# One PSUM ring of three bank pairs, a new order on GpSimd, and a later last projection in a decoder layer

**Profiler page.** The page is one execution under the profiler, slowest core; times in us unless marked ns, Lnnn a source line. Parts: engine busy times, 40 slices in busy tenths (PEclk is TensorE's granted clock), DMA queues, the critical chain, the costliest instruction groups (busy, mean ns, idle before and its releaser), DMA issues.

```text
span 280.5 us, 6893 instructions
## 1 busy us (share of the span) xinstructions
PE 205.8 (73%) x2490; PEld 130.2 (46%) x2490; DVE 183.3 (65%) x490; ACT 127.3 (45%) x257; POOL 132.6 (47%) x275
## 2 busy tenths in 40 slices
PE   1884759478887758787777769986979679666692
PEld 1542433345655536355444546654757445233240
DVE  2698151644368996577698595786585588746763
ACT  1140110223656644465565654663566725602363
POOL 4316762142456751754674863641242135822476
PEclk9999595955769986799999995998899999959599
DMA  6537999603631878057575684572000000000011
GB/s 191 132 104 251 199 350 240 154 9 113 116 115 28 207 157 182 9 152 188 116 190 156 138 198 123 117 188 45 4 1 6 2 4 19 20 19 19 0 39 37
DMA packets 24342, 30.42 MB, mean 108 GB/s; under 512 B 3213, under 2 KB 22262, under 8 KB 22774
## 3 DMA queue, kind: packets, MB, share of 16 engines
q1 hardware_dynamic: 23654, 28.95, 41.2%
q10 hardware_dynamic: 656, 1.05, 1.8%
HBM read 16.00 MB, written 13.63 MB: 106 GB/s over the span
## 4 chain that ended last, share of the span: by engine, by line
PE 35%; DVE 27%; issue 14%; POOL 11%; DMA 6%; ACT 3%; SPq 1%; ACTq 0%; POOLq 0%; DVEq 0%
DVE smax L921 14%; PE ps_single L546 6%; DVE xh L882 6%; PE ps_pair L498 6%; PE ps_x L578 5%; PE ps_single L529 3%; PE ps_pair L531 3%; DMA qst<-scratch 2%; DMA scratch<-part 2%; PE ps_pair L510 2%; PE ps_pair L445 2%; PE ps_pair L462 2%; POOL two L1075 2%; POOL rest L1054 2%; PE ps_pair L562 2%
## 5 line engine op out<-in xcount | busy, mean ns | idle before, releaser
L921 DVE TENSOR_REDUCE smax<-ps_single 128x4 f32<-128x512 f32 x128 | 82.3, 684 | 32.9 <-PE ps_single L546 31.8
L740 ACT ACTIVATE probs<-ps_pair 128x1024 f32<-128x1024 f32 x64 | 65.4, 1024 | 28.0 <-PE ps_pair L562 27.4
L546 PE MATMUL ps_single<-kst,qst 48*128 48x128 bf16 x512 | 28.7, 237 | 30.2 <-DVE smax L921 26.8
L578 PE MATMUL ps_x<-probs,vpad 128*32 128x128 f32 x1024 | 38.1, 294 | 1.6 <-ACT att_t L756 1.6
L546 PEld LDWEIGHTS ps_single<-kst,qst 48*128 48x128 bf16 x512 | 17.6, 101 | 44.9 <-DVE smax L921 34.7
L1111 POOL CAST shift<-smax 128x16 bf16<-128x16 f32 x32 | 6.3, 196 | 55.7 <-DVE smax L921 55.5
L578 PEld LDWEIGHTS ps_x<-probs,vpad 128*32 128x32 f32 x1024 | 28.6, 117 | 6.4 <-ACT probs L740 1.9
L562 PE MATMUL ps_pair<-qst,kst 50*128 50x128 bf16 x512 | 27.6, 230 | 0.0
L498 PE MATMUL ps_pair<-xt,wt 128*128 128x512 f32 x32 | 20.9, 806 | 4.4 <-ACT xt L672 4.4
L882 DVE TENSOR_SCALAR xh<-hid,moments,rstd 128x128 f32<-128x128 f32 x48 | 22.1, 521 | 3.1 <-POOL rstd L1019 3.1
L529 PE MATMUL ps_single<-experts_s,vself 128*128 128x512 f32 x32 | 18.8, 673 | 5.1 <-DVE acc L910 5.1
(11 more groups left out here) (120 smaller groups left out, 342.7 us busy)
## 6 DMA issues: line engine op xcount, KB each, us to landing
scratch<-part SPq DMA_DIRECT2D x16, 384.0 KB, 3.0
kst<-scratch SPq DMA_DIRECT2D x16, 384.0 KB, 5.9
qst<-scratch SPq DMA_DIRECT2D x14, 384.0 KB, 6.2
scratch<-part SPq DMA_DIRECT2D x16, 256.0 KB, 3.2
scratch<-part SPq DMA_DIRECT2D x16, 128.0 KB, 2.8
qst<-shift_t SPq DMA_DIRECT2D x64, 4.0 KB
out<-hid SPq DMA_DIRECT2D x8, 128.0 KB, 1.8
hid<-in_x SPq DMA_DIRECT2D x1, 768.0 KB, 6.0
```

Source lines behind the costliest of these rows:

```text
L546: ins = pe.matmul(ps_single[(at + a) % 2][:, N * p:N * p + N], qst[rows, ring, GB * half + p, cols], kst[rows, ring, GB * half + p, cols], ...
L578: last = pe.matmul(ps_x[32 * j:32 * j + 32, N * a:N * a + N], vpad[u % 2][:, 4 * a + j, 32 * s:32 * s + 32], probs[u % 2][:, j // 2, a, (2 ...
L740: nc.scalar.activation(probs[u % 2][:, half, :, :, :].rearrange("m a p n -> m (a p n)"), ps[:, :, :].rearrange("m k n -> m (k n)"), ACT.Ex ...
L921: nc.vector.tensor_reduce(smax[u % 2][:, a, GB * half:GB * half + GB], ps[:, :].rearrange("n (p m) -> n p m", p=GB), AX.X, ALU.max).then_i ...
```

**Starting point.**

| what | value |
| --- | --- |
| median of 3 runs | 281.12 us (278.13 to 284.37) |
| the profiled execution | 282.52 us, span 280.5 us |
| mean granted TensorE clock | 0.872 of full speed |
| busy: TensorE, VectorE, ScalarE, GpSimd | 205.8, 183.3, 127.3, 132.6 us |
| chain that ended last: TensorE, VectorE, issue, GpSimd, DMA | 35%, 27%, 14%, 11%, 6% |

**Reference program.**

```python
x = x + self_attention(layernorm(x))        # 16 heads of 8, rotary q and k, softmax
x = x + cross_attention(layernorm(x), ctx)  # 16 heads of 8, biases, output projection
x = x + moe(layernorm(x))                   # 8 experts of 128x128, top 2 by softmax of the router
```

**Patch.** The two PSUM rings become one ring of three pairs, used by scores, shifted scores and projections in one order. Scores take a whole pair per half, so two maxima of 128x512 become one of 128x2x512. An expert's eight products take one pair, freed by two readers. On GpSimd, the step's residual add and its shift come ahead of the add and split work of the LATE table. The fourth group's self-attention projections leave the prologue and go into steps -3 to 0; the context's first two groups move from steps -3 to 0 into steps 1 to 6. Stores are written one step later in the table, and loads mostly one step later too. The norm of the third stage, the router and the first experts move one to two steps earlier. In the prologue, ScalarE issues the store of tile 1 in place of its load.

```diff
 MID = {
-    -3: (("context_x", 0),),
-    -2: (("context_k", 0), ("context_x", 1)),
-    -1: (("context_v", 0), ("context_k", 1)),
-    0: (("context_v", 1),),
-    1: (("offset", 0),),
-    2: (("context_x", 2),),
-    7: (("xh", CROSS, 0),),
+    -3: (("self_x", 3),),
+    -2: (("self_k", 3),),
+    -1: (("self_q", 3),),
+    0: (("self_v", 3),),
+    1: (("context_x", 0),),
+    2: (("context_k", 0),),
+    3: (("context_v", 0),),
+    4: (("context_x", 1),),
+    5: (("context_k", 1),),
+    6: (("context_v", 1),),
+    7: (("xh", CROSS, 0), ("offset", 0)),
...
 LATE = {
...
-    9: (("split_a", 9),),
-    10: (("split_b", 9), ("store", 9), ("moments", CROSS, 1)),
-    11: (("root", CROSS, 1), ("load", 9), ("split_a", 10)),
-    12: (("split_b", 10), ("store", 10)),
...
+    9: (("load", 8), ("split_a", 9)),
+    10: (("split_b", 9), ("moments", CROSS, 1)),
+    11: (("root", CROSS, 1), ("store", 9), ("split_a", 10)),
+    12: (("load", 9), ("split_b", 10)),
...
-    22: (("split_b", 15), ("store", 15)),
-    23: (("load", 15), ("moments", FFN, 0)),
...
+    22: (("load", 14), ("split_b", 15), ("moments", FFN, 0)),
+    23: (("root", FFN, 0), ("store", 15)),
+    24: (("load", 15),),
...
-        ps_single = [stack.enter_context(nc.psum_tensor(f"ps_single{n}", [128, 512], F32)) for n in range(2)]
-        ps_pair = [stack.enter_context(nc.psum_tensor(f"ps_pair{n}", [128, 2, 512], F32)) for n in range(2)]
+        ps_ring = [stack.enter_context(nc.psum_tensor(f"ps_ring{n}", [128, 2, 512], F32)) for n in range(PLACES)]
...
+            def place(*fill):
+
+                at = ring_at[fill]
+                if at >= PLACES:
+                    for reader in READERS[order[at - PLACES][0]]:
+                        read_by(pe, reader, at - PLACES)
+                return ps_ring[at % PLACES]
...
             def scores(u, half):
...
-                at = single_at["scores", u, half, 0]
-                free_single(at - 2)
-                free_single(at - 1)
+                ps = place("scores", u, half)
...
+            def maxima(u, half):
+
+                ps = place("scores", u, half)
+                if half == 0:
                     need(dve, shift_done, u - 1)
-                nc.vector.tensor_reduce(smax[u % 2][:, a, GB * half:GB * half + GB], ps[:, :].rearrange("n (p m) -> n p m", p=GB),
-                                        AX.X, ALU.max).then_inc(single_free["dve"], 1)
+                nc.vector.tensor_reduce(smax[u % 2][:, :, GB * half:GB * half + GB], ps[:, :, :].rearrange("n a (p m) -> n a p m", p=GB),
+                                        AX.X, ALU.max).then_inc(ring_free["dve"], 1)
...
                 for work in LATE.get(t, ()):
-                    if work[0] != "expert":
+                    if work[0] == "root":
                         extra(*work)
...
-                for work in MID.get(t, ()) + LATE.get(t, ()):
-                    if work[0] == "expert":
+                for work in LATE.get(t, ()):
+                    if work[0] != "root":
                         extra(*work)
```

More of the change, by code:

```diff
@@ L75 @@
     -2: (("split_a", 5),),
[L76 to L80, removed]
-    4: (("load", 6), ("split_a", 7)),
[L82 to L85, removed]
-    9: (("split_a", 9),),
-    10: (("split_b", 9), ("store", 9), ("moments", CROSS, 1)),
@@ L98 @@
-    21: (("load", 14), ("split_a", 15)),
-    22: (("split_b", 15), ("store", 15)),
-    23: (("load", 15), ("moments", FFN, 0)),
[L101 to L107, removed]
+    -1: (("split_b", 5),),
+    0: (("store", 5), ("add", 6)),
+    1: (("load", 5), ("split_a", 6)),
@@ new lines @@
+    2: (("split_b", 6),),
+    3: (("store", 6), ("add", 7)),
+    4: (("load", 6), ("split_a", 7)),
+    5: (("split_b", 7),),
+    6: (("store", 7), ("split_a", 8), ("moments", CROSS, 0)),
+    7: (("root", CROSS, 0), ("load", 7), ("split_b", 8)),
+    8: (("store", 8),),
+    9: (("load", 8), ("split_a", 9)),
+    10: (("split_b", 9), ("moments", CROSS, 1)),
+    11: (("root", CROSS, 1), ("store", 9), ("split_a", 10)),
+    12: (("load", 9), ("split_b", 10)),
+    13: (("store", 10), ("split_a", 11)),
@@ new lines @@
+    14: (("load", 10), ("split_b", 11), ("moments", CROSS, 2)),
+    15: (("root", CROSS, 2), ("store", 11), ("split_a", 12)),
+    16: (("load", 11), ("split_b", 12)),
+    17: (("store", 12), ("split_a", 13)),
+    18: (("load", 12), ("split_b", 13), ("moments", CROSS, 3)),
+    19: (("root", CROSS, 3), ("store", 13), ("split_a", 14)),
+    20: (("load", 13), ("split_b", 14)),
+    21: (("store", 14), ("split_a", 15)),
+    22: (("load", 14), ("split_b", 15), ("moments", FFN, 0)),
+    23: (("root", FFN, 0), ("store", 15)),
@@ L108 @@
+    24: (("load", 15),),
+    26: (("moments", FFN, 1),),
+    27: (("root", FFN, 1),),
+    28: (("logits", 1),),
+    29: (("route_max", 0), ("route_first", 0)),
+    30: (("route_second", 0), ("route_gates", 0), ("moments", FFN, 2), ("expert", 0)),
+    31: (("root", FFN, 2), ("expert", 1)),
+    32: (("ffn_x", 2), ("expert", 2)),
     33: (("logits", 2), ("expert", 3)),
-    34: (("expert", 5),),
-    35: (("moments", FFN, 3), ("root", FFN, 3), ("expert", 6), ("xh", FFN, 3)),
-    36: (("ffn_x", 3), ("expert", 7)),
@@ L112 @@
-    37: (("logits", 3), ("route_max", 1)),
+    34: (("moments", FFN, 3), ("expert", 4)),
+    35: (("root", FFN, 3), ("xh", FFN, 3), ("expert", 5)),
+    36: (("ffn_x", 3), ("expert", 6)),
+    37: (("logits", 3), ("expert", 7), ("route_max", 1)),
     38: (("route_first", 1),),
@@ L116, with ring_order @@
 FIRST, LAST = -AHEAD, 32 + B - 1
[L119 to L122, removed]
+READERS = {"self_x": ("act",), "self_v": ("act",), "self_k": ("dve",), "self_q": ("dve",), "cross_x": ("act",), "cross_q": ("act",),
+           "context_x": ("act",), "context_k": ("act",), "context_v": ("act",), "offset": ("act",), "ffn_x": ("act",),
+           "logits": ("act",), "expert": ("act", "dve"), "scores": ("dve",), "shifted": ("act",)}
+PLACES = 3
+BEFORE = [(k, g) for g in range(NG - 1) for k in ("self_x", "self_k", "self_q", "self_v")]
 XT_USES = [w for w in BEFORE if w[0] == "self_x"] + [
-    w for t in range(FIRST, LAST + 1) for table in (MID, LATE) for w in table.get(t, ()) if w[0] in ("cross_x", "context_x")]
+    w for t in range(FIRST, LAST + 1) for table in (MID, LATE) for w in table.get(t, ()) if w[0] in ("self_x", "cross_x", "context_x")]
 XT_LAST = {"self_x": "self_v", "cross_x": "cross_q", "context_x": "context_v"}
[L129 to L145, removed]
+def ring_order():
+    fills = list(BEFORE)
     for t in range(FIRST, LAST + 1):
@@ L148, in ring_places @@
             if 0 <= t + AHEAD < U:
-                for a in range(2):
-                    fill(single, single_reader, ("scores", t + AHEAD, half, a), "dve")
+                fills.append(("scores", t + AHEAD, half))
             if half == 1:
-                for work in MID.get(t, ()):
-                    extra(work)
+                fills += [w for w in MID.get(t, ()) if w[0] in READERS]
             if 0 <= t < U:
[L155 to L158, removed]
+                fills.append(("shifted", t, half))
+        fills += [w for w in LATE.get(t, ()) if w[0] in READERS]
+    return fills
 def build(nc, x, ctx_in, wq1, wk1, wv1, wq2, bq2, wk2, bk2, wv2, bv2, wo2, bo2, router, experts,
@@ L168, in sem @@
             return stack.enter_context(nc.semaphore(name))
-        ps_single = [stack.enter_context(nc.psum_tensor(f"ps_single{n}", [128, 512], F32)) for n in range(2)]
-        ps_pair = [stack.enter_context(nc.psum_tensor(f"ps_pair{n}", [128, 2, 512], F32)) for n in range(2)]
+        ps_ring = [stack.enter_context(nc.psum_tensor(f"ps_ring{n}", [128, 2, 512], F32)) for n in range(PLACES)]
         ps_x = stack.enter_context(nc.psum_tensor("ps_x", [128, 512], F32))
         ps_y = stack.enter_context(nc.psum_tensor("ps_y", [128, 512], F32))
-        single_at, pair_at, single_reader, pair_reader = ring_places()
+        order = ring_order()
+        ring_at = {fill: n for n, fill in enumerate(order)}
         constants_s = sb("constants_s", [128, 5, 128])
@@ L243, in build @@
             sem(n) for n in ("ones_done", "wide_done", "ident_done", "minus_done", "pool_const", "w_ps", "w_sb"))
-        single_full, pair_full = sem("single_full"), sem("pair_full")
-        single_free = {e: sem(f"single_free_{e}") for e in ("act", "dve")}
-        pair_free = {e: sem(f"pair_free_{e}") for e in ("act", "dve")}
+        ring_full = sem("ring_full")
+        ring_free = {e: sem(f"ring_free_{e}") for e in ("act", "dve")}
         stat_done, moments_done, rvar_done, rstd_done, xh_done, rope_fast, rope_done = (
@@ L310, in full_of, with read_by, read, written @@
             return context_full[g % 2] if kind == "context_k" else full[(n if n < 2 * NG else g) % 2]
[L312 to L334, removed]
+        def read_by(eng, reader, at):
+            eng.wait_ge(ring_free[reader], sum(reader in READERS[fill[0]] for fill in order[:at + 1]))
```

(139 more changed lines are left out.)

121 lines of the change are left out of this document (49 added, 72 removed).

**Estimate beforehand.** The prediction took the loop to be bound by a hand-over between TensorE's scores and VectorE's reductions, not by one engine. Its terms, -12 - 5 - 2 + 15, came to about -4 us: 277 us, range 265 to 289.

**Effect.** Run time went up by 8.7%.

The changed kernel takes 305.33 us (median of 4 runs, 300.97 to 306.64); the kernel before took 282.62 us beside it (278.13 to 284.37). The ratio is 1.087, with a 95% interval of 1.061 to 1.112: slower. In the profiled executions the span grew from 280.5 to 303.7 us and the mean granted TensorE clock fell from 0.872 to 0.817.

What follows compares the result with a forecast made beforehand.

Steps and rivals of the forecast that it cites:

- the strongest way to a slower time: In the loop: removing the two waits returns only 3 us, four load stalls win, about 286 us; slower by over 2%: 0.29.
- The stall: At four group changes TensorE waits some 4 us for late cross-query loads: 16 us, one old wait given back, net +15.
- the hand-over of scores to VectorE: In the loop, removing this wait and the shift's wait saves 0.3 to 0.5 us per step, about 30 steps: 12 us.
- The shift ahead of the splits: In split steps, GpSimd's shift no longer waits behind a split after the reductions; its gain is within the 12 us.
- The last projection out of the prologue: Last group's projection leaves the prologue, about 10 us with transposes and copies; work refills the first steps, so 5 us credited.
- The router and the first experts a step earlier: The router's work starts a step earlier, saving 2 us.

**Why the prediction was wrong.**

It forecast 277 us with a range of 265 to 289, and the kernel took 305.3. It had the right mechanism on the losing side, and called it the strongest way to a slower time, but sized it at about half and set it against gains that the loop did not give.

The main cause is where the change puts the transfers of the cross-attention tiles: each query tile is stored one step later and loaded only in the step just before its first scores. TensorE, which works in order, then stands still at the head of steps 13, 17, 21 and 25 until the load has landed, 6.6, 4.7, 6.0 and 3.3 us, and the step behind each stall runs at a granted clock of about 0.5. Those eight steps together took 29.5 us more. Moved alone into the old kernel, these late transfers of the four query tiles made it 302.6 us (ratio 1.090); put back in the changed kernel together with the key tiles' transfers they took it from 305.3 to 286.2 us, and with GpSimd's old order as well to 278.9 us. The query tiles' transfers put back without the key tiles' left it at 297.6 us: three of the four stores then stood behind the late load of a key tile, and their last parts took 5.1 to 6.5 us to land, in place of 2.7 to 3.3 with the key tiles' transfers put back as well.

- **The stall was to cost about 4 us at each of four group changes, 16 us, with about 1 us of that given back: mis-sized, at 15 us against 29.5.** The way was right: the load was to land 9.4 us after the start of its step, and steps 12, 16 and 20 lasted 10.3, 10.2 and 10.1 us. Step 24 lasted 12.4 us, as its load went out 5.7 us into the step and not 3.2. So the four steps grew by 21.1 us. And the clock was put at nothing: after each stall the next step ran at a granted clock of about 0.5 and took 6.7 to 7.8 us in place of 4.6 to 6.0, 8.4 us more over the four.
- **The loop was taken to be bound by the hand-over of scores to VectorE, so that the ring and the earlier shift would give 0.3 to 0.5 us in each of some 30 steps, 12 us: this step failed.** Outside the eight steps around the group changes, the loop from step -3 to 28 went from 119.1 to 117.3 us, 1.9 us less. TensorE's wait of the scores for VectorE's reductions did go, from 26.8 to 6.1 us (who waits for whom: us, times, longest; before, then after):

```profile
PE ps_single L546 <- DVE smax L921: 26.8, 36, 2.4
PE ps_ring L508 <- DVE smax L861: 6.1, 5, 1.8
```

But steps 22, 23 and 27, with the same 70 matmuls each in both kernels, took 11.8 us together before and after. In step 23 TensorE was busy for 3.42 of 3.89 us before and for 3.50 of 4.06 after, so a gain of 0.3 to 0.5 us would have needed nearly all the idle time that it had. VectorE's wait for scores, from which the gain was taken, was 31.8 us before and is 31.2 with the late transfers and GpSimd's order put back. A wait that one engine shows was counted as time that could be had. No run changes the ring alone, so what it gives or costs by itself is not shown.

- **The shift ahead of the splits was counted as a gain only.** It does shorten steps with a split: step 10 took 3.65 us in the changed kernel and 7.06 before. Two profiles with the transfers put back that differ only in it are 8.7 us apart outside the steps around the group changes. But the split then ends behind the next step's shift, the store behind that, and the load behind the store. With the transfers put back and the shift first, the kernel takes 286.2 us, with the splits first 278.9 us.
- **The last projection out of the prologue was to give 5 us: right in kind, its size open.** The loop begins 10.9 us sooner, but a part is paid back: steps -3 to 6, which took the work on, went from 46.3 to 49.8 us, and with only the late transfers moved into the old kernel they took 41.7 us. By the start of step 7 the changed kernel is 7.3 us ahead of the kernel before, and 2.0 us ahead of that run.
- **The router and the first experts a step earlier were to give 2 us: wrong sign.** Steps 29 to 31 took 6.1 us more. In the trace of the changed kernel expert 0 stands ahead of the last unit's work (timeline: start, us, engine, line, work, [idle before]):

```profile
237.36 3.33 PE L494 MATMUL ps_ring<-experts_s,vself 128*128 128x512 f32 x4
...
240.62 0.40 PE L523 MATMUL ps_ring<-qst,kst 50*128 50x128 bf16 x8
...
241.40 0.46 ACT L662 ACTIVATE prod<-ps_ring,gbias,gate 128x128 f32<-128x128 f32 x1 [4.86 <-DVE gbias L810]
...
243.84 1.94 PE L539 MATMUL ps_x<-probs,vpad 128*32 128x128 f32 x32 [2.01 <-ACT att_t L699]
```

The products take 3.33 us of TensorE, and ScalarE, in order too, waits 4.86 us for the gates before it can start the last unit's exponentials. But with eight experts moved back, steps 29 to 31 became 6.3 us shorter and the rest 6.6 us longer, so it is not the places of these eight that cost. From step 29 to the end all seven profiles with the new ring took 73.6 to 74.6 us and both with the two old rings 68.2 us. So these 6 us come with the change, whatever the transfers and GpSimd's order are; whether with the ring or with the rest of the tables stays open.

By terms, in the profiled executions: -10.9 (prologue) - 1.9 (other steps) + 21.1 (stalls) + 8.4 (the steps after them) + 6.4 (from step 29) = +23.1 us, where 23.2 was measured.

**What to carry to other kernels.**

Price a transfer's place by the distance from its issue to its first use, in the steps that it really crosses: here it was 6.5 to 7.5 us wherever the landing set the start of the scores, and a slot in the step before its use, 4.2 us long where nothing waited, could not hide it. Follow the whole chain when an engine's order is changed: putting a short urgent task first delayed the split, the store and the load behind it, and the gain of 8.7 us in some steps was paid with 11.7 us in others. A stall of TensorE was paid twice here, once as the wait (21.1 us over four) and once in the steps behind it at the lower clock (8.4 us). Before a wait is counted as a gain, see how much of the step its engine is idle at all.

**What the hardware showed that was not expected.**

- The steps behind the stalls, at a granted clock of about 0.5, took 2.1 us more each (8.4 us over four), though the stalls were only 3.3 to 6.6 us long and TensorE had run at a granted clock of 1.00 for 17.6 us before the first. At one of the four the clock had fallen 5 us ahead of the stall.
- A store issued just behind a 384 KB load needed 5.65 us until the load that waits for it could go out, against 2.4 us when the earlier load was older.
- One maximum over two banks (128x1024) took 1.22 us, where two over one bank each (128x512), back to back, took 1.29 us from start to end (0.68 us each, overlapping): 0.07 us less for the same elements.
